# Values of an attention layer taken out of PSUM by VectorE with the bias, in place of a bias matmul and a ScalarE copy

### Which function is being tuned?

```python
# x: (2, 4096, 2048); xn = layernorm(x)
Q = (xn @ Wq.T + bq).reshape(b, t, 32, 64).transpose(0, 2, 1, 3)
K = (xn @ Wk.T + bk).reshape(b, t, 8, 64).transpose(0, 2, 1, 3)
V = (xn @ Wv.T + bv).reshape(b, t, 8, 64).transpose(0, 2, 1, 3)
Q, K = rope(Q, K)
attn = softmax(Q K^T / 8) V                     # 4 query heads share a head of K and V
out = attn.reshape(b, t, 2048) @ Wo.T + bo
ffn = (silu(xn @ w_gate.T) * (xn @ w_up.T)) @ w_down.T
return x + out + ffn
```

### Which lines change?

VectorE adds the bias while it takes a value tile out of its bank. `bv_sb` now holds the bias in all 128 rows, the matmul with ones is gone, and so is ScalarE's copy. The additions have places of their own in VectorE's program. The load of `bv_sb` has a semaphore of its own, for which VectorE waits; TensorE's first wait covers one load less.

```diff
@@ tensor_body
-        t.wait_ge(d_cst, 16 * 3)
+        t.wait_ge(d_cst, 16 * 2)
@@ vals
             if i >= 2:
-                t.wait_ge(ac_v, i - 1)
+                t.wait_ge(ve_v, i - 1)
             for dc in range(NDC):
...
-                t.matmul(bank(4 + i % 2), xn[:, o:o + 128], wv_sb[:, TW * dc:TW * (dc + 1)],
-                         start=(dc == 0), stop=False)
-            t.matmul(bank(4 + i % 2), ones_bf[:, :], bv_sb[:, :], start=False, stop=True).then_inc(pe_v, 1)
+                mm = t.matmul(bank(4 + i % 2), xn[:, o:o + 128], wv_sb[:, TW * dc:TW * (dc + 1)],
+                         start=(dc == 0), stop=(dc == NDC - 1))
+            mm.then_inc(pe_v, 1)
@@ vector_body
+        def stored(i):
+            v.wait_ge(pe_v, i + 1)
+            v.wait_ge(d_bv, 16)
+            dst = kv[:, :].rearrange("q (p e) -> q p e", p=4)[:, :, 4096 + 128 * i:4096 + 128 * (i + 1)]
+            v.tensor_tensor(dst, bank(4 + i % 2).rearrange("q (p e) -> q p e", p=4),
+                            bv_sb[:, :].rearrange("q (p e) -> q p e", p=4), ALU.add).then_inc(ve_v, 1)
+
         for n in range(4):
             stats(n)
             shift(n)
+        for i in range(4):
+            stored(i)
...
         for n, i in ((4, 0), (5, 1), (6, 2), (7, 3), (8, -1), (9, -1), (10, 4), (11, 5), (12, 6), (13, -1)):
             late = n >= 10 or i < 0
+            if 7 <= n <= 10:
+                stored(n - 3)
             if late:
                 stats(n)
                 shift(n)
...
                 rope_cos(i, cs, need)
+            if pair < 2:
+                stored(4 * tt + 2 * pair)
             if n + 6 < NTILE:
                 stats(n + 6)
+            if pair < 2:
+                stored(4 * tt + 2 * pair + 1)
             if before >= 0:
                 rope_rest(i, cs, dst)
@@ scalar_body
-        def stored(i):
-            s.wait_ge(pe_v, i + 1)
-            dst = kv[:, :].rearrange("q (p e) -> q p e", p=4)[:, :, 4096 + 128 * i:4096 + 128 * (i + 1)]
-            s.copy(dst, bank(4 + i % 2).rearrange("q (p e) -> q p e", p=4)).then_inc(ac_v, 1)
-
         for g in range(8 * NTT):
             tt, k = g // 8, g % 8
-            if k < 4:
-                stored(4 * tt + k)
-            else:
+            if k >= 4:
                 evict(4 * tt + k - 4, bk_sb[:, k - 4:k - 3])
@@ gpsimd_body
-        g.dma_start(out=bv_sb[:, :], in_=dr["bv_t"][:, :]).then_inc(d_cst, 16)
+        g.dma_start(out=bv_sb[:, :], in_=dr["bv_t"][:, :]).then_inc(d_bv, 16)
@@ _prep_inputs
-    bv_t = np.zeros((128, 512), f32)
-    bv_t[0, :] = bv
+    bv_t = np.ascontiguousarray(np.broadcast_to(bv, (128, 512)))
```

More of the change, by code:

```diff
@@ L241, in build_nc @@
     d_cst = sem("d_cst")
+    d_bv = sem("d_bv")
     d_cf = sem("d_cf")
@@ L255, in build_nc @@
     ac_ln, ac_rs, ac_xn, ac_te = sem("ac_ln"), sem("ac_rs"), sem("ac_xn"), sem("ac_te")
-    ac_ev, ac_sq, ac_v, ac_bl, ac_be = sem("ac_ev"), sem("ac_sq"), sem("ac_v"), sem("ac_bl"), sem("ac_be")
+    ac_ev, ac_sq, ve_v, ac_bl, ac_be = sem("ac_ev"), sem("ac_sq"), sem("ve_v"), sem("ac_bl"), sem("ac_be")
     ac_exp, ac_th = sem("ac_exp"), sem("ac_th")
@@ L415, in tensor_body @@
         t.wait_ge(ac_sq, NPROJ)
-        t.wait_ge(ac_v, NTILE)
+        t.wait_ge(ve_v, NTILE)
         t.wait_ge(ve_r3, NPROJ)
```

### Where does the old version spend its time?

How to read it: one execution, slowest core, us unless ns; L and a number is a source line. 1 busy time by engine, 2 the same in 40 slices (tenths; PEclk the granted TensorE clock), 3 DMA queues, 4 the chain that set the end, 5 groups by cost and what they waited for, 6 DMA issues and landing times.

```text
span 2553.1 us, 40834 instructions; the slowest of 8 cores (2550.4 to 2553.1 us)
## 1 busy us (share of the span) xinstructions
PE 2494.9 (98%) x13536; PEld 1007.1 (39%) x13536; DVE 1578.2 (62%) x1671; ACT 1388.4 (54%) x1476; POOL 135.2 (5%) x255
## 2 busy tenths in 40 slices
PE   5799999999999999999999999999999999999999
PEld 3345444333333333333333333333333444444444
DVE  2566466688888888888888888888888300000000
ACT  3667533677777777777777777777777100000000
POOL 1000000000000000000000000000000000000000
PEclk9999999999999999999999999999999999999999
DMA  8455234222233233223233222223222765555552
GB/s 209 140 149 155 61 44 71 37 49 49 41 62 56 52 61 56 49 46 50 43 58 58 49 44 50 45 56 63 46 43 50 179 142 109 108 111 112 108 106 51
DMA packets 56490, 195.78 MB, mean 77 GB/s; under 512 B 7008, under 2 KB 7136, under 8 KB 52192
## 3 DMA queue, kind: packets, MB, share of 16 engines
q0 software_dynamic: 35120, 126.04, 30.3%
q1 hardware_dynamic: 21168, 67.14, 7.9%
HBM read 298.21 MB, written 16.78 MB: 123 GB/s over the span
## 4 chain that ended last, share of the span: by engine, by line
PE 97%; ACT 1%; issue 1%; DVE 1%; DMA 0%; DVEq 0%; SPq 0%; ACTq 0%
PE ps L408 37%; PE ps L462 22%; PE ps L361 11%; PE ps L376 10%; PE ps L287 8%; PE ps L325 5%; PE ps L383 2%; PE ps L279 1%; PE ps L395 1%; ACT xn L688 1%; PE ps L296 1%; PE ps L301 0%; DVE st_sb L481 0%; DMA xs<-x_n 0%; PE ps L327 0%
## 5 line engine op out<-in xcount | busy, mean ns | idle before, releaser
L752 ACT ACTIVATE ptab<-ps,negb_sb 128x1024 bf16<-128x1024 f32 x1024 | 1084.4, 1111 | 340.6 <-PE ps L361 337.4
L605 DVE TENSOR_TENSOR acc<-acc,ptab 128x1024 f32<-128x1024 f32 x736 | 901.2, 1224 | 181.6 <-ACT ptab L752 144.8
L408 PE MATMUL ps<-xn,ring 128*128 128x512 bf16 x4096 | 975.4, 381 | 0.0
L408 PEld LDWEIGHTS ps<-xn,ring 128*128 128x128 bf16 x4096 | 359.1, 98 | 577.9 <-issue 216.2
L659 DVE SCALAR_TENSOR_TENSOR out_sb<-ps,bo_sb,xr_sb 128x512 f32<-128x512 f32 x32 | 22.6, 746 | 520.2 <-PE ps L462 520.2
L361 PE MATMUL ps<-qa,kv 64*128 64x512 bf16 x2048 | 311.6, 382 | 3.4 <-DVE ncol L514 2.2
L376 PE MATMUL ps<-ptab,kv 128*64 128x512 bf16 x2048 | 269.1, 384 | 0.1
L462 PE MATMUL ps<-kv,ring 128*128 128x512 bf16 x1024 | 226.4, 379 | 0.0
L361 PEld LDWEIGHTS ps<-qa,kv 64*128 64x128 bf16 x2048 | 71.3, 93 | 223.0 <-issue 223.0
L376 PEld LDWEIGHTS ps<-ptab,kv 128*64 128x64 bf16 x2048 | 96.8, 109 | 143.0 <-issue 84.1
L462 PEld LDWEIGHTS ps<-kv,ring 128*128 128x128 bf16 x1024 | 100.1, 98 | 121.0 <-issue 0.4
(11 more groups left out here) (76 smaller groups left out, 1412.1 us busy)
## 6 DMA issues: line engine op xcount, KB each, us to landing
xs<-x_n SPq DMA_DIRECT2D x32, 1024.0 KB, 6.7
ring<-wg_t POOLq DMA_DIRECT2D x64, 512.0 KB, 5.6
ring<-wu_t POOLq DMA_DIRECT2D x64, 512.0 KB, 6.5
ring<-wd_t POOLq DMA_DIRECT2D x64, 512.0 KB, 5.7
ring<-wq_t POOLq DMA_DIRECT2D x16, 512.0 KB, 6.1
spill<-gst SPq DMA_DIRECT2D x32, 256.0 KB, 6.6
ring<-wo_t POOLq DMA_DIRECT2D x16, 512.0 KB, 8.2
xr_sb<-xr_t SPq DMA_DIRECT2D x16, 512.0 KB, 8.4
```

Of the source, the lines that this page charges most:

```text
L408: mm = t.matmul(bank(6 + up), wslot(wi)[:, 128 * dc:128 * (dc + 1)], xn[:, 8192 * th + TW * dc:8192 * th + TW * (dc + 1)], start=(dc == 0) ...
L605: v.tensor_tensor(acc[:, :], before, ptab[:, o:o + 1024], ALU.add).then_inc(ve_ad, 1)
L752: s.activation(ptab[:, o:o + 1024], ps[:, 1024 * u:1024 * (u + 1)], AF.Exp, bias=negb_sb[:, :], scale=0.125).then_inc(ac_exp, 1)
```

### How long did it take before?

| what | value |
|---|---|
| three timed runs | 2836.3, 2555.23, 2794.61 us (median 2794.61) |
| the profiled execution, its own time | 2554.68 us |
| span of its slowest core | 2553.1 us (all cores 2550.4 to 2553.1) |
| busy over the span | TensorE 2494.9 us (98%), VectorE 1578.2 us (62%), ScalarE 1388.4 us (54%) |
| chain that ended last | TensorE 97%, ScalarE 1%, VectorE 1%, issue 1% |
| busy in 30 to 100 us (70 us) | TensorE 55.31, VectorE 26.15, ScalarE 34.06 us; granted clock 0.95 |
| busy in 100 to 140 us (40 us) | TensorE 29.93, VectorE 24.61, ScalarE 25.67 us; granted clock 0.87 |
| busy in 140 to 250 us (110 us) | TensorE 110.00, VectorE 68.88, ScalarE 78.44 us; granted clock 1.00 |

### What happened to the run time?

Change in run time: -0.29%.

The changed kernel took 2547.21 us (median of 11 runs), against 2555.23 us for the kernel before (11 runs beside them). The ratio is 0.9971, 95% interval 0.9959 to 0.9982: about 7.4 us faster (2554.7 x 0.0029). In some executions the cores of one die show a lower granted clock and take longer: the medians in this document are over all runs, while the ratios and the profiles leave such executions out.

The account below looks back on a forecast made before the run. TensorE, busy without a gap from 140 us, was taken to bound the kernel; savings of 5.2, 0.9 and 1.2 us sum to 7.3 us off 2554.68 us, forecasting 2547 us, between 2539 and 2557 us.

Parts of the forecast that it names:

- A bias matmul costs 0.22 us: Value tiles: each loses one 512-column matmul worth 0.216 us, from sixteen taking 3.45 us; the row's mean 379 is latency.
- TensorE sets the pace from 140 us to the end: From 140 us to the end TensorE is busy without a gap, so time taken out reaches the kernel's end.
- Tiles 8 to 31 save 24 x 0.216 = 5.2 us: Value tiles 8 to 31: one bias matmul of 0.216 us less in each, 5.2 us saved in all.
- VectorE's additions bring no new wait of TensorE: Value projection: 32 additions of about 0.68 us, 22 us in all; banks wanted again only 4 us later, no new wait.
- Tiles 0 to 7 save 2.1 us: First eight value tiles: tiles 0 to 3 save 0.9 us, tiles 4 to 7 save 1.2 us.
- a link of tiles 4 to 7: Tiles 4 to 7, TensorE waiting on ScalarE's evictions: each link 0.3 us shorter without matmul and copy, 1.2 us.
- The rival: Additions behind late statistics free banks late; six groups each pay 2.5 us against 7.3 us saved: about 2562 us; no separate chance.

### Why was the prediction right?

The time was forecast as 2547 us, between 2539 and 2557, within 2% of the time before; it measured 2547.21. That the two agree within 0.2 us is in part luck: 1.0 us more was gained ahead of tile 8 than forecast and 0.7 us less behind it. The range also held the time before, 2554.68 us, so the time alone says little about the mechanism; the runs with one half of the change each say more. **The main cause of the gain is that the 32 bias matmuls left TensorE's stream: with them left out alone, and ScalarE still copying, the kernel took 2546.91 us against 2554.71; with only the copies moved to VectorE, and the matmuls kept, 2554.69 us.** The move to VectorE by itself gave no time; it is there so that the bias is still added.

Point by point:

- *A bias matmul costs 0.22 us and not the 379 ns that its row in the profile gives.* Right. The step between value tiles went from 4.12 to 3.90 us, and a group of four tiles from 33.79 to 32.92 us, four times 0.22. By 379 ns the sum would have been 12 us. The Trainium skill, "TensorE: Matmul & The Clock Gate", section "Single matmul latency", gives (398 + N)/2.4 ns for one matmul at full clock; for 512 columns that is 379 ns, and the trace's 379 ns agrees. The Trainium skill, same page, section "Back-to-back issue gap", gives 518 cycles for 512 columns as the isolated gap between matmuls, an estimate of 0.216 us at 2.4 GHz, which agrees with 3.45 us for 16 here. The same section of the Trainium skill gives about 131 ns for a sustained stream of weight loads and matmuls of 512 columns; this stream of both runs at 216 ns, and the measurement decides.
- *TensorE sets the pace from 140 us to the end, so what leaves its stream reaches the end.* Right: from key block 28 to the end the two kernels take 2233.32 and 2233.25 us, so nothing is given back there, as far as cores that differ by up to 1.7 us can tell. It isn't quite without a gap: between 400 and 480 us TensorE was busy for 74.8 of 80 us before and 75.2 us after, in waits for VectorE and ScalarE where attention begins. Those waits are nearly as long in both.
- *Tiles 8 to 31 save 24 x 0.216 = 5.2 us.* Nearly right: 4.5 us in the profiled executions, 5.4 us where the matmul alone was left out. Of the difference 0.34 us is a wait that the prediction had not seen (next point); the rest lies between tiles 8 and 12, where the first tile runs in part below full clock (16 matmuls in 5.19 us before and 5.13 us after on the slowest core, instead of 3.45). That stretch took 35.6 us on all six cores before; after, it took 34.4 to 34.7 us on three cores, whose granted clock from 100 to 140 us was 0.91, and 35.1 us on the other three, where it was 0.87.
- *VectorE's additions bring no new wait of TensorE.* Wrong by 0.34 us: once, between tiles 16 and 20, TensorE waits for a result of VectorE. It isn't the load of 692 ns per addition: with every addition done twice VectorE had 17.1 us more to do in 180 us, the wait was gone, and the kernel took 2547.81 us. Nor is it the order of the additions around that result: with the change made on tiles 8 to 31 alone the order there is the same, and these tiles took 32.93 us, without the wait. In the changed kernel, and with only the copies moved, VectorE shows an idle of 0.43 to 0.44 us ahead of an operation that leads to the result, ended by nothing that the profile shows; in the two kernels without the wait that idle isn't there. The kernel before has one of 0.36 us nearly as many records into VectorE's program (572 against 574), ahead of another operation, where it delays nothing. So the idle seems to go with a place in the program, and what stands there decides whether it costs anything; what causes it stays open.
- *Tiles 0 to 7 save 2.1 us, because there matmul and copy both lie on the chain.* The size is in order, one term of it was not. The start of tile 8 moved by 3.1 us, but it moved by 0.6 us too when only later tiles were changed, and by 3.0 us when the matmul was left out alone, though eight matmuls are 1.7 us; cores of one run differ by 1 to 3 us there, and what gave the rest isn't shown. Within a link of tiles 4 to 7, from a tile's start to the start of the first eviction, 4.41 us became 4.18 without the matmul and 4.37 without the copy. The link was forecast to be 0.3 us shorter, 0.13 of it the copy's, and is 0.25 us shorter (4.16 us in the changed kernel); the copy's share is 0.04 us, because TensorE's transposes run under the copy for 0.46 us and the eviction couldn't start before their end anyway.
- *The rival, in which the additions free their banks late and each group pays 2.5 us,* would have shown as longer groups. Of the five groups from tile 12 on, four are 0.87 us shorter, and one 0.52 us.

### What carries over to other kernels?

Where TensorE runs without gaps, a small matmul costs the distance between matmuls in the chain of waits (3.45 us / 16 here), not the duration in its row, and taking it out gave that distance, once for each time it ran. Moving an eviction from one engine with slack to another gave nothing by itself (2554.69 us against 2554.71); look whether another engine's work runs under it before you count it on a chain. To see whether an engine that runs its program in order still has slack, double its new work: the time tells more than its busy share.

### What was not expected?

VectorE's place in its program mattered more than its load: an idle of 0.44 us with no visible cause cost TensorE 0.34 us in the changed kernel, an idle of 0.36 us at nearly the same count of records cost the kernel before nothing, and 17.1 us of added work in 180 us cost nothing. The Trainium skill, "Runtime: NRT & Kernel Launch", section "Instruction fetch mechanics", says that an engine's instructions are fetched in blocks of 256, with a cost at each boundary that is mostly hidden. No run here shows whether the idle is such a boundary.
